# Second bias of a mixture's experts: from a matmul in the combination to an addition as a result leaves PSUM

## The chip, the cores and the metric

The kernel runs on one core of a Trainium2 chip. The metric is the device time of one execution in microseconds (us). A core has a matrix engine (TensorE, PE in the rows, PEld its weight loads), VectorE (DVE), ScalarE (ACT), GpSimd (POOL), and SyncE (SP), which here only issues DMAs. The DMA engines are 16 and are shared by all queues. Results of matmuls land in PSUM, everything else is held in SBUF, and tensors in DRAM are reached by DMA.

## The reference

A graph network over 3,125 nodes of 256 features and 50,000 edges. Its parts follow each other, each added to x: three graph convolutions, a mixture of 16 experts, a graph attention, a mixture of 8 experts. The change touches the two mixtures. The second one is, cut to what matters:

```
logits = xf @ gate_w + gate_b
probs = softmax(logits)
top2_vals, top2_idx = top_k(probs, 2)
for each expert e:                       # cw is 0 but for the two chosen experts
    h = gelu(xf @ w1[e] + b1[e])
    y = h @ w2[e] + b2[e]
    acc = acc + cw[:, e] * y
x = x + acc
```

The first mixture has relu in place of gelu, weights its two experts by a softmax over their two logits, adds the result to the normed input, and ends in a layer norm with gamma and beta. For every node the output is x + w0 * (y0 + b2[e0]) + w1 * (y1 + b2[e1]); where the bias is added is free.

## The kernel before, in words

A mixture runs in stages, each a block that every engine leaves together: moments and gate scores; `choose` (two experts and two weights for each node, VectorE alone); a sort that groups the node rows by expert into chunks of 128; `experts`; and `combine`. There are 64 chunks in the first mixture (`moe0`) and 56 in the second (`moe1`), each with one expert, whose number lies in `moe.owner`. The nodes form 25 tiles of 128; the last has 53 rows.

`experts` (L1763): GpSimd gathers the rows of a chunk from DRAM, six chunks ahead (L1791). TensorE turns them (L1864), multiplies by the first weights (L1879), ScalarE adds the first bias and applies the function (L1817), TensorE multiplies by the second weights (L1890), VectorE copies the 128x256 result from PSUM to one of four buffers `y` (L1852), and GpSimd scatters it to the table `y_table` in DRAM (L1801), where the two results of a node lie side by side. VectorE's program goes by pairs of chunks: two copies of weights (L1835), two of turned rows (L1831), two of results. SyncE has no program in this stage.

`combine` (L1896): SyncE and ScalarE fetch `y_table` back (L1919), one DMA of 256 KB for each tile, in five pieces of five tiles; pieces 0, 2, 4 by SyncE and 1, 3 by ScalarE, each piece with a semaphore. For each tile TensorE turns the tile's row of the table `moe.combine` (each node's weight for every expert, zeros but for two; L1962), ScalarE copies that to SBUF (L1953), TensorE multiplies it by all second biases (L1972, two passes of 32-bit data), and VectorE adds the product to x (L1992), then the two weighted results (L1982, twice). In `moe0` the base is not x but a normed row that ScalarE makes for each tile (L1942). In `moe1` SyncE writes the output after every fifth tile (L1929), and at the end four tiles (L1932) and the last 53 rows (L1934). `moe.combine` is built in `choose` by five instructions of VectorE (L1754 to L1756).

The order on each engine is the order in which the code is written; engines wait for each other by semaphores only.

Of the kernel before, what the change touches and what calls it, by code (L numbers as in the profile page):

```python
# [14 lines left out]

# [11 lines left out]
ALU = mybir.AluOpType  # L27
# [1600 lines left out]
class Moe:  # L1628


    def __init__(self, k, ctx, name, experts, chunks, gate_w, gate_b, w1, b1, w2, b2):
        sb = lambda n, s, d=F32: ctx.enter_context(k.nc.sbuf_tensor(f"{name}_{n}", s, d))
        self.name, self.e, self.c = name, experts, chunks
        self.gate_w, self.gate_b, self.w1, self.b1, self.w2, self.b2 = gate_w, gate_b, w1, b1, w2, b2
        self.gate = sb("gate", [P, 2, experts])
        self.gate_bias = sb("gate_bias", [P, experts])
        self.score = sb("score", [P, TILES, experts])
        self.b1_t = sb("b1_t", [P, experts, FF // P])
        self.b2_sb = sb("b2_sb", [experts, D])
        self.weight = sb("weight", [P, TILES, 2])  # L1640
        self.combine = sb("combine", [P, TILES, experts])
# [25 lines left out]
def load_small(k, eng, moe):  # L1667
    with k.nc.allow_non_contiguous_dma(reason="the bias of a hidden unit goes to the unit's partition"):
        eng.dma_start(moe.gate[:], moe.gate_w.rearrange("(k p) e -> p k e", p=P)).then_inc(moe.small, 16)
        eng.dma_start(moe.gate_bias[:], moe.gate_b.partition_broadcast(P)).then_inc(moe.small, 16)  # L1670
        eng.dma_start(moe.b1_t[:].rearrange("p e f -> p (e f)"),
                      moe.b1.rearrange("e (f p) -> p (e f)", p=P)).then_inc(moe.small, 16)
        eng.dma_start(moe.b2_sb[:], moe.b2[:, :]).then_inc(moe.small, 16)


SMALL_LOADS = 64
# [10 lines left out]
def choose(k, moe, softmax_first, key, node, valid, loads):  # L1687
# [8 lines left out]
    with ctx:  # L1696
        top, which = sb("top", [P, TILES, 8]), sb("which", [P, TILES, 8], U32)
        ids, tmp, peak, node_f = sb("ids", [P, TILES, 2]), sb("tmp", [P, TILES, e]), sb("peak", [P, TILES]), sb("node_f", [P, TILES, 2])
# [19 lines left out]
        def _(dve):  # L1718
# [44 lines left out]
def experts(k, moe, xn_table, y_table, func):  # L1763
# [6 lines left out]
    with ctx:  # L1770
# [8 lines left out]
        AHEAD = 6  # L1779
        all_w1, all_w2 = (k.big[:, j * moe.e * 1024:(j + 1) * moe.e * 1024].rearrange("p (e w) -> p e w", w=1024)  # L1780
# [3 lines left out]
        block = ctx.enter_context(nc.Block())  # L1784

# [36 lines left out]
        def _(dve):  # L1822
# [18 lines left out]
            for i in range(turns):  # L1841
                mine = owners(k, dve, moe.owner, i * U + 2, U, moe.e - 1)
                for pair in range(0, U, 2):
# [4 lines left out]
                    for r in (pair, pair + 1):  # L1848
# [3 lines left out]
                        dve.tensor_copy(y[:, r % Y, :], ps[:, 6 + r % 2, 0:D]).then_inc(y_ready, 1)  # L1852
# [43 lines left out]
def combine(k, moe, y_table, result, add_norm, out=None):  # L1896
# [3 lines left out]
    nc, ps = k.nc, k.ps  # L1900
    e = moe.e
    ctx, sem, sb = phase(k, moe.name + "_combine")
    with ctx:  # L1903
        got = room(k, 0, [TILES, 2 * D])[0]
        cw_t, part = sb("cw_t", [e, 3, P]), sb("part", [P, 3, D])
        flipped, cw_back, biased, parted, first_added, summed = (
            sem(n) for n in ("flipped", "cw_back", "biased", "parted", "first_added", "summed"))
        fetched = [sem(f"fetched{j}") for j in range(RING)]
        if add_norm:
            xn, shift, shift_ready, xn_ready = sb("xn", [P, 2, D]), sb("shift", [P, TILES]), sem("shift_ready"), sem("xn_ready")  # L1910
# [3 lines left out]
        pieces = [range(j * RING, (j + 1) * RING) for j in range(RING)]  # L1914
# [7 lines left out]
        def _(sp):  # L1922
            for j in range(0, RING, 2):
                fetch(sp, j)
# [13 lines left out]
        def _(act):  # L1938
            def normed(t):
                if t >= 2:  # L1940
                    act.wait_ge(parted, t - 1)
                act.activation(xn[:, t % 2, :], k.x[:, t, :], ACT.Identity, bias=shift[:, t:t + 1],  # L1942
                               scale=k.rstd[:, t:t + 1]).then_inc(xn_ready, 1)

            for j in range(1, RING, 2):
# [11 lines left out]
        @block.tensor  # L1957
        def _(pe):
            def flip(t):
                if t >= 3:  # L1960
                    pe.wait_ge(cw_back, t - 2)
                pe.transpose(ps[0:e, t % 3, 0:P], moe.combine[:, t, :], k.ident[:]).then_inc(flipped, 1)  # L1962

            flip(0)
            flip(1)
            for t in range(TILES):
                if t + 2 < TILES:
                    flip(t + 2)
                pe.wait_ge(cw_back, t + 1)
                if t >= 3:  # L1970
                    pe.wait_ge(parted, t - 2)
                pe.matmul(ps[:, 3 + t % 3, 0:D], cw_t[:, t % 3, :], moe.b2_sb[:], start=True, stop=True).then_inc(biased, 1)  # L1972

        @block.vector
        def _(dve):
# [5 lines left out]
            def add(t, j, to):  # L1981
                return dve.scalar_tensor_tensor(to, got[:, t, j * D:(j + 1) * D], weight[:, 2 * t + j:2 * t + j + 1],  # L1982
                                                part[:, t % 3, :], ALU.mult, ALU.add)

            for n in range(TILES + 2):
                if n < TILES:
                    if add_norm:
                        dve.wait_ge(xn_ready, n + 1)
                    dve.wait_ge(biased, n + 1)
                    if n >= 3:  # L1990
                        dve.wait_ge(summed, n - 2)  # L1991
                    dve.tensor_tensor(part[:, n % 3, :], xn[:, n % 2, :] if add_norm else k.x[:, n, :], ps[:, 3 + n % 3, 0:D],  # L1992
                                      ALU.add).then_inc(parted, 1)
                if 0 <= n - 1 < TILES:
                    if (n - 1) % RING == 0:
                        dve.wait_ge(fetched[(n - 1) // RING], 16 * RING)
                    dve.wait_ge(parted, n)
                    add(n - 1, 0, part[:, (n - 1) % 3, :]).then_inc(first_added, 1)
                if n >= 2:
                    dve.wait_ge(first_added, n - 1)  # L2000
                    add(n - 2, 1, result[:, n - 2, :]).then_inc(summed, 1)
# [389 lines left out]
```

## Time and profile before

| | us |
|---|---|
| median of 3 runs | 2750.4 (2750.37 to 2750.7) |
| profiled execution, its own time | 2751.99 |
| its span | 2750.2 |
| `choose` of moe0, first L1754 to L1757 | 1342.97 to 1346.01 |
| `choose` of moe1, first L1754 to L1757 | 2422.69 to 2424.70 |
| combine of moe0, first fetch to VectorE's last result | 1656.03 to 1699.93 |
| combine of moe1, first fetch to VectorE's last result | 2700.16 to 2743.72 |

The profiled execution took 1.8 us more than its span, and 1.6 us more than the median of the runs. A timeline row gives start, duration, engine, line, operation, output and inputs, the count of merged instructions, and in brackets how long the engine had been idle and what released it. "q" after an engine's name is its sequencer (ACTq and SPq issue DMAs). In a row of a stretch, the busy time of an engine stands beside the number of its instructions; DMA share is the mean over the 16 DMA engines.

### The profile page before, as it was taken

The numbers are of one execution on the slowest core, as the hardware profiler recorded it, in microseconds if no ns is written. First come the engines' busy times: TensorE is split into PE (matmuls) and PEld (weight loads), VectorE is DVE, ScalarE is ACT, GpSimd is POOL, SyncE is SP. The second block draws the span as 40 slices with busy tenths as digits, with TensorE's granted clock in tenths as the row PEclk, the third lists the DMA queues.
The fourth block names the chain that finished last, engine by engine and source line by source line (L and its number), as shares of the span: only waits on it lengthen the run. The fifth ranks groups of instructions, "written<-read, shape, count | busy, mean of one in ns | idle before, by whom it ended". The sixth has DMA issues, their size and how long they took to land. (4 is left out here: it accounts for less than half of the span.)

```text
span 2750.2 us, 46104 instructions
## 1 busy us (share of the span) xinstructions
PE 2215.3 (81%) x12837; PEld 1592.5 (58%) x12838; DVE 1647.8 (60%) x4987; ACT 771.9 (28%) x2118; POOL 1234.6 (45%) x1235
## 2 busy tenths in 40 slices
PE   5899888769999999997469995377878886329996
PEld 2222333348886667665459992366767674329993
DVE  7999999982332323223564436657777777773335
ACT  0299677441211110000233322211111110223331
POOL 0277100007744773772055552077777775125550
PEclk7699999969999999998579995668787878559996
DMA  3000122163334434322612222041111110102224
GB/s 78 1 1 1 58 94 91 65 178 99 107 103 121 120 91 132 96 72 80 227 41 71 71 63 97 18 149 30 30 30 30 30 30 17 44 8 69 67 68 150
DMA packets 230506, 201.09 MB, mean 73 GB/s; under 512 B 48298, under 2 KB 203390, under 8 KB 230360
## 3 DMA queue, kind: packets, MB, share of 16 engines
q1 hardware_dynamic: 158664, 131.01, 15.4%
q0 software_dynamic: 38816, 48.30, 6.8%
q10 hardware_dynamic: 32880, 19.99, 2.3%
q8 instruction: 72, 1.18, 0.2%
q14 instruction: 74, 0.61, 0.1%
HBM read 136.81 MB, written 61.88 MB: 72 GB/s over the span
## 5 line engine op out<-in xcount | busy, mean ns | idle before, releaser
L2136 POOL DMA_INDIRECT gat_sum_msg<-gat_table,gat_sum_idx x416 | 392.9, 944 | 197.8 <-issue 123.7
L1202 POOL DMA_INDIRECT order_packed<-edges,order_at x416 | 398.1, 957 | 144.7 <-issue 135.9
L1260 PE MATMUL ps<-big 128*128 128x384 f16 (+1 forms) x2700 | 415.6, 314 | 0.6 <-DMA big<-big 0.6
L1260 PEld LDWEIGHTS ps<-big 128*128 128x128 bf16 x2700 | 263.8, 98 | 145.3 <-DMA big<-big 1.0
L2170 PE MATMUL ps<-big,gat_sum_hot 128*128 128x260 f32 x832 | 265.1, 474 | 90.0 <-DVE big L2226 89.8
L2170 PEld LDWEIGHTS ps<-big,gat_sum_hot 128*128 128x128 f32 x832 | 182.4, 235 | 153.8 <-DVE big L2226 123.4
L850 PE MATMUL ps<-big 128*128 128x400 f16 x992 | 211.9, 339 | 34.3 <-DVE big L820 20.0
L1879 PEld LDWEIGHTS ps<-moe_experts_x_t,moe_experts_w 128*128 128x128 f32 x1920 | 226.9, 194 | 4.9 <-issue 1.9
L1879 PE MATMUL ps<-moe_experts_x_t,moe_experts_w 128*128 128x128 f32 x1920 | 227.5, 278 | 1.1 <-DVE moe_experts_x_t L1831 1.1
L1254 PE MATMUL ps<-big 128*128 128x257 bf16 x1875 | 219.0, 276 | 7.6 <-DVE big L1372 4.1
L1890 PE MATMUL ps<-big,moe_experts_hid_t 128*128 x960 | 217.8, 380 | 3.8 <-ACT moe_experts_hid_t L1817 3.8
L2226 DVE TENSOR_TENSOR big<-big,ps 128x260 f32 x416 | 176.8, 425 | 67.6 <-issue 30.4
L1817 ACT ACTIVATE moe_experts_hid_t<-ps,moe_b_t 128x128 f32<-128x128 f32 x480 | 136.1, 370 | 284.6 <-PE ps L1879 284.5
L1801 POOL DMA_INDIRECT y_table<-moe_experts_y,moe_target x120 | 126.3, 1052 | 188.2 <-DVE moe_experts_y L1852 168.4
L1254 PEld LDWEIGHTS ps<-big 128*128 128x128 f16 x1875 | 184.1, 98 | 38.4 <-issue 5.6
L822 DVE TENSOR_SCALAR big<-iota_h,slots_number 128x800 f16<-128x800 f16 x496 | 205.9, 415 | 0.0
L1890 PEld LDWEIGHTS ps<-big,moe_experts_hid_t 128*128 128x128 f32 x960 | 177.9, 190 | 26.9 <-issue 5.4
L732 POOL TENSOR_SCALAR big<-iota_h,big 125x128 bf16<-125x128 f16 x100 | 120.7, 1213 | 160.5 <-DVE big L673 112.9
L1835 DVE COPY moe_experts_w<-big 128x1024 f32 x124 | 92.3, 744 | 155.9 <-PE ps L1879 155.9
L850 PEld LDWEIGHTS ps<-big 128*128 128x128 f16 x992 | 95.4, 96 | 151.1 <-issue 107.4
L2104 ACT COPY big<-ps 128x512 f32<-128x512 f32 x104 | 57.2, 587 | 341.7 <-PE ps L2153 341.7
L1791 POOL DMA_INDIRECT moe_experts_rows<-xn_table,moe_slot x124 | 121.2, 977 | 45.2 <-issue 36.9
(402 smaller groups left out, 3461.0 us busy)
## 6 DMA issues: line engine op xcount, KB each, us to landing
big<-counts SPq DMA_DIRECT2D x105, 480.0 KB, 3.8
counts<-big SPq DMA_DIRECT2D x100, 200.0 KB, 1.9
big<-in_L_ffn_w SPq DMA_DIRECT2D x8, 2048.0 KB, 13.7
pieces<-big ACTq DMA_DIRECT2D x75, 192.0 KB
big<-counts SPq DMA_DIRECT2D x30, 320.0 KB, 3.2
big<-in_L_ffn_W SPq DMA_DIRECT2D x4, 2048.0 KB, 18.2
big<-y_table SPq DMA_DIRECT2D x28, 256.0 KB, 7.1
order_packed<-edges,order_at POOLq DMA_INDIRECT x416
```

The costliest lines, as they stand in the source:

```text
L822: dve.tensor_scalar(numbers[:, n % (2 * batch), 0:GROUP], k.iota_h[:, 0:GROUP], s.number[:, n:n + 1], None, ALU.is_equal).then_inc(number_ ...
L850: last = pe.matmul(flat[:, bass.ds(here[n % batch] + j * 512, width)], rows[:, n // batch % 2, n % batch, :], numbers[:, n % (2 * batch), ...
L1202: pool.indirect_dma_start(out=slots.packed[:, c:c + 1], out_offset=None, in_=edges[:, :], in_offset=bass.IndirectOffsetOnAxis(ap=slots.at[ ...
L1254: last = pe.matmul(sums(jj, i, width), adj[:, jj % 2, w, i * P:(i + 1) * P], part[:, 0, q, w, 0:width], start=(first and q == 0), stop=(fi ...
L1260: last = pe.matmul(sides(jj, half, width), part[:, n % 2, q, w, half * P:(half + 1) * P], adj[:, jj % 2, w, 0:width], start=(first and q = ...
L1801: pool.indirect_dma_start(out=y_table[:, :], out_offset=bass.IndirectOffsetOnAxis(ap=moe.target[:, n:n + 1], axis=0), in_=y[:, n % Y, :], ...
L1817: last = act.activation(hid_t[:, r % 2, f * P:(f + 1) * P], ps[:, 4 + r % 2, f * P:(f + 1) * P], func, bias=moe.b1_t[:, bass.ds(mine[r], 1 ...
L1879: last = pe.matmul(ps[:, 4 + r % 2, f * P:(f + 1) * P], w1[:, r % 2, h * FF + f * P:h * FF + (f + 1) * P], x_t[:, r % 2, h * P:(h + 1) * P ...
L1890: last = pe.matmul(ps[:, 6 + r % 2, 0:D], hid_t[:, r % 2, f * P:(f + 1) * P], w2[:, :, f * D:(f + 1) * D], start=(f == 0), stop=(f == KF - 1))
L2136: pool.indirect_dma_start(out=msg[:, g, c, :], out_offset=None, in_=table[:, :], in_offset=bass.IndirectOffsetOnAxis(ap=idx[:, g, c:c + 1] ...
L2170: pe.matmul(sums[c], hot[:, g, c, :], val[:, g % 2, c, :], start=True, stop=True).then_inc(summed, 1)
L2226: dve.tensor_tensor(here, here, sums[c], ALU.add).then_inc(added, 1)
```

## The change

The matmuls of `combine` and what served them go: the table `moe.combine` and its five instructions in `choose`, the load of all second biases (`b2_sb`), the turning, the copy and the product of each tile. In their place `experts` gets a program on SyncE: for each chunk it reads the expert's number, and loads that expert's row of 256 biases onto all 128 partitions (128 KB), into one of four buffers; from the fifth chunk on, it first waits until the result four chunks back has been formed. VectorE's copy of a result becomes an addition of that buffer, and waits for its load too.

`combine` keeps two instructions a tile on VectorE, and, in `moe0`, one on ScalarE with four buffers instead of two. Results are fetched in seven pieces of 1, 2, 3, 4, 5, 5, 5 tiles; SyncE has pieces 0, 2, 4, 6 (14 tiles) and ScalarE 1, 3, 5 (11 tiles). VectorE now waits for a piece before the tile's first addition.

```diff
 def choose(k, moe, softmax_first, key, node, valid, loads):
-            number = k.iota_f[:, 0:e].unsqueeze(1).to_broadcast(wide)
-            for j in range(2):
-                out = moe.combine[:] if j == 0 else tmp[:]
-                link(dve.tensor_tensor(out, number, ids[:, :, j:j + 1].to_broadcast(wide), ALU.is_equal))
-                link(dve.tensor_tensor(out, out, moe.weight[:, :, j:j + 1].to_broadcast(wide), ALU.mult))
-            link(dve.tensor_tensor(moe.combine[:], moe.combine[:], tmp[:], ALU.add))
 def experts(k, moe, xn_table, y_table, func):
+        b2, b2_got = sb("b2", [P, Y, D]), [sem(f"b2_got{r}") for r in range(Y)]
+        @block.sync
+        def _(sp):
+            for i in range(turns):
+                mine = owners(k, sp, moe.owner, i * U, U, moe.e - 1)
+                for r in range(U):
+                    n = i * U + r
+                    if n >= Y:
+                        sp.wait_ge(y_ready, n - Y + 1 + 2)
+                    sp.dma_start(b2[:, n % Y, :], moe.b2[bass.ds(mine[r], 1), :].rearrange("e d -> (e d)").partition_broadcast(P)
+                                 ).then_inc(b2_got[n % Y], 16)
...
-                        dve.tensor_copy(y[:, r % Y, :], ps[:, 6 + r % 2, 0:D]).then_inc(y_ready, 1)
+                        dve.wait_ge(b2_got[r % Y], 16 * ((i * U + r) // Y + 1))
+                        dve.tensor_tensor(y[:, r % Y, :], ps[:, 6 + r % 2, 0:D], b2[:, r % Y, :], ALU.add).then_inc(y_ready, 1)
 def combine(k, moe, y_table, result, add_norm, out=None):
-        fetched = [sem(f"fetched{j}") for j in range(RING)]
+        sizes = [1, 2, 3, 4, 5, 5, 5]
+        firsts = list(itertools.accumulate(sizes, initial=0))
+        pieces = [range(firsts[j], firsts[j + 1]) for j in range(len(sizes))]
+        fetched = [sem(f"fetched{j}") for j in range(len(pieces))]
...
-        pieces = [range(j * RING, (j + 1) * RING) for j in range(RING)]
@@ ScalarE
-            for t in range(TILES):
-                act.wait_ge(flipped, t + 1)
-                if t >= 3:
-                    act.wait_ge(biased, t - 2)
-                act.copy(cw_t[:, t % 3, :], ps[0:e, t % 3, 0:P]).then_inc(cw_back, 1)
-                if add_norm:
-                    normed(t)
+                for t in range(TILES):
+                    if t >= AHEAD:
+                        act.wait_ge(first_added, t - AHEAD + 1)
+                    act.activation(xn[:, t % AHEAD, :], k.x[:, t, :], ACT.Identity, bias=shift[:, t:t + 1],
+                                   scale=k.rstd[:, t:t + 1]).then_inc(xn_ready, 1)
@@ TensorE: the whole program of the stage goes
@@ VectorE
-            for n in range(TILES + 2):
+            for n in range(TILES + 1):
                 if n < TILES:
+                    if n in firsts:
+                        j = firsts.index(n)
+                        dve.wait_ge(fetched[j], 16 * sizes[j])
                     if add_norm:
                         dve.wait_ge(xn_ready, n + 1)
-                    dve.wait_ge(biased, n + 1)
-                    if n >= 3:
-                        dve.wait_ge(summed, n - 2)
-                    dve.tensor_tensor(part[:, n % 3, :], xn[:, n % 2, :] if add_norm else k.x[:, n, :], ps[:, 3 + n % 3, 0:D],
-                                      ALU.add).then_inc(parted, 1)
...
+                    add(n, 0, xn[:, n % AHEAD, :] if add_norm else k.x[:, n, :]).then_inc(first_added, 1)
+                if n >= 1:
+                    dve.wait_ge(first_added, n)
+                    add(n - 1, 1, result[:, n - 1, :]).then_inc(summed, 1)
```

Three places show how this stands on the engines. The first is VectorE in the second mixture's `choose`, from the two weights on to the end of the block; before:

```order
L1742 COPY moe_weight<-moe_choose_top 128x50
L1754 TENSOR_TENSOR moe_combine<-iota_f,moe_choose_ids 128x200
L1755 TENSOR_TENSOR moe_combine<-moe_combine,moe_weight 128x200
L1754 TENSOR_TENSOR moe_choose_tmp<-iota_f,moe_choose_ids 128x200
L1755 TENSOR_TENSOR moe_choose_tmp<-moe_choose_tmp,moe_weight 128x200
L1756 TENSOR_TENSOR moe_combine<-moe_combine,moe_choose_tmp 128x200
L1757 TENSOR_SCALAR moe_key<-moe_choose_ids 128x50
```

After the change the same stretch, with the line numbers of the changed file:

```order
L1740 COPY moe_weight<-moe_choose_top 128x50
L1749 TENSOR_SCALAR moe_key<-moe_choose_ids 128x50
L1751 CAST moe_choose_node_f<-moe_node 128x50
L1752 TENSOR_SCALAR moe_valid<-moe_choose_node_f 128x50
L1694 UNCONDITIONAL_BRANCH
```

Five instructions are gone and nothing takes their place.

The second is VectorE from the last result of the second mixture's experts into its combination; before, where `ps` is PSUM, `big` holds the fetched results and `x_sb` is x:

```order
L1852 COPY moe_experts_y<-ps 128x256 x2
L1770 UNCONDITIONAL_BRANCH
L1974 UNCONDITIONAL_BRANCH
L1992 TENSOR_TENSOR moe_combine_part<-x_sb,ps 128x256 x2
L1982 SCALAR_TENSOR_TENSOR moe_combine_part<-big,moe_weight,moe_combine_part 128x256
L1992 TENSOR_TENSOR moe_combine_part<-x_sb,ps 128x256
L1982 SCALAR_TENSOR_TENSOR moe_combine_part<-big,moe_weight,moe_combine_part 128x256
L1982 SCALAR_TENSOR_TENSOR x_sb<-big,moe_weight,moe_combine_part 128x256
```

After the change, where `moe_experts_b` is the buffer of second biases:

```order
L1839 COPY moe_experts_w<-big 128x1024
L1835 COPY moe_experts_x_t<-ps 128x256 x2
L1857 TENSOR_TENSOR moe_experts_y<-ps,moe_experts_b 128x256 x2
L1762 UNCONDITIONAL_BRANCH
L1955 UNCONDITIONAL_BRANCH
L1963 SCALAR_TENSOR_TENSOR x_sb<-big,moe_weight,x_sb 128x256 x50
L1907 UNCONDITIONAL_BRANCH
```

Three instructions a tile have become two, and none of them reads PSUM; the copy of a result has become an addition at the same place.

The third is SyncE from the last load of the first mixture's weights on; before:

```order
L1657 DMA big<-in_L_ffn_w 128x16x256
L434 UNCONDITIONAL_BRANCH
L1921 UNCONDITIONAL_BRANCH
L1919 DMA big<-y_table 128x512 x14
L1919 DMA big<-y_table 53x512
```

After the change, the start of the stage of the experts on SyncE:

```order
L1656 DMA big<-in_L_ffn_w 128x16x256
L435 UNCONDITIONAL_BRANCH
L1779 UNCONDITIONAL_BRANCH
L420 TENSOR_LOAD moe_owner
L1787 ISA
L1787 DMA moe_experts_b<-in_L_ffn_b 128x256
```

The last two rows come once for each chunk, and the load of eight experts' numbers (L420) once for eight chunks, all of them ahead of the fetches of the combination, of which SyncE now has 14 instead of 15.

## Rows read from the trace of the kernel before

**Rows 1.** the chain that ended last: start us, us, engine and line.
```profile
by line: PE ps L1972 1.0%; PE ps L1962 0.2%; ACTq L1919 0.2%; DVE x_sb L1982 0.1%; DVE moe_combine_part L1982 0.1%; DVE moe_combine_part L1992 0.0%; issue 0.0%; DVEq L1903 0.0%; ACT moe_combine_cw_t L1953 0.0%; DVEq L1991 0.0%
2705.45 1.22 PE ps L1972 x2
...
2737.49 1.16 PE ps L1972 x2
```

**Rows 2.** second combination, timeline: start us, us, engine, line, operation, idle before and releaser.
```profile
2700.16 7.01 SPq L1919 DMA_DIRECT2D big<-y_table  x15
...
2735.77 0.42 DVE L1992 TENSOR_TENSOR moe_combine_part<-x_sb,ps 128x256 f32<-128x256 f32 x1 [0.24 <-PE ps L1972]
...
2737.23 0.42 DVE L1992 TENSOR_TENSOR moe_combine_part<-x_sb,ps 128x256 f32<-128x256 f32 x1 [0.24 <-PE ps L1972]
...
2742.44 0.48 DVE L1982 SCALAR_TENSOR_TENSOR moe_combine_part<-big,moe_weight,moe_combine_part 128x256 f32<-128x256 f32 x1
2742.84 0.88 DVE L1982 SCALAR_TENSOR_TENSOR x_sb<-big,moe_weight,moe_combine_part 128x256 f32<-128x256 f32 x2
2743.74 0.37 SPq L1932 DMA_DIRECT2D out_x<-x_sb  x1
```

**Rows 3.** first combination, timeline, same columns.
```profile
1656.04 4.95 ACTq L1919 DMA_DIRECT2D big<-y_table  x10
...
1661.25 0.60 ACT L1942 ACTIVATE moe_combine_xn<-x_sb,moe_combine_shift,rstd 128x256 f32<-128x256 f32 x1
...
1699.05 0.88 DVE L1982 SCALAR_TENSOR_TENSOR big<-big,moe_weight,moe_combine_part 128x256 f32<-128x256 f32 x2
```

**Rows 4.** stretches of time: length, busy per engine, PEclk, DMA share, GB/s.
```profile
core 0: us, PE busy (x) PEld busy (x) DVE busy (x) ACT busy (x) POOL busy (x), PEclk, DMA share, GB/s
1672.00:1673.00 1.00, 1.00 (x3) 0.20 (x2) 0.75 (x3) 0.67 (x2) 0.00 (x0) 0.50 1.04 402
1673.00:1674.00 1.00, 1.00 (x3) 0.50 (x2) 1.00 (x3) 0.61 (x2) 0.00 (x0) 0.50 0.35 133
...
1677.00:1678.00 1.00, 1.00 (x3) 0.58 (x3) 0.75 (x3) 0.28 (x2) 0.00 (x0) 0.50 0.03 10
...
1700.00:1740.00 40.00, 0.00 (x0) 0.00 (x0) 35.68 (x107) 1.51 (x2) 13.67 (x1) 0.50 0.00 0
...
2721.00:2722.00 1.00, 1.00 (x3) 0.58 (x3) 0.76 (x3) 0.25 (x1) 0.00 (x0) 0.50 0.07 25
...
2723.00:2724.00 1.00, 1.00 (x2) 0.39 (x2) 0.90 (x3) 0.25 (x1) 0.00 (x0) 0.50 0.02 7
```

**Rows 5.** stretches of 0.5 us at the end, same columns.
```profile
2744.50:2745.00 0.50, 0.00 (x0) 0.00 (x0) 0.00 (x0) 0.00 (x0) 0.00 (x0) 0.50 0.63 225
...
2748.00:2748.50 0.50, 0.00 (x0) 0.00 (x0) 0.00 (x0) 0.00 (x0) 0.00 (x0) 0.50 0.07 25
```

**Rows 6.** choice of experts, VectorE, timeline.
```profile
1342.97 0.57 DVE L1754 TENSOR_TENSOR moe_combine<-iota_f,moe_choose_ids 128x400 f32<-128x400 f32 x1
...
1346.01 0.19 DVE L1757 TENSOR_SCALAR moe_key<-moe_choose_ids 128x50 int32<-128x50 f32 x1
...
2422.69 0.37 DVE L1754 TENSOR_TENSOR moe_combine<-iota_f,moe_choose_ids 128x200 f32<-128x200 f32 x1
...
2424.70 0.19 DVE L1757 TENSOR_SCALAR moe_key<-moe_choose_ids 128x50 int32<-128x50 f32 x1
```

**Rows 7.** experts' stage of the first mixture, columns as in Rows 4.
```profile
1410.00:1640.00 230.00, 230.00 (x1602) 217.57 (x1601) 92.16 (x184) 70.71 (x248) 123.24 (x121) 1.00 0.23 70
```

**Rows 8.** two VectorE lines: ns min/median/max, first and last start.
```profile
L1852 DVE COPY moe_experts_y<-ps x120: 423/424/426, 1416.7 to 2693.6; 128x256 f32<-128x256 f32 x120
...
L1992 DVE TENSOR_TENSOR moe_combine_part<-moe_combine_xn,ps x25: 420/421/422, 1662.7 to 1697.5; 128x256 f32<-128x256 f32 x25
```

**Rows 9.** DMA issues: queue, count, KB each, median us to landing.
```profile
xn_table<-moe_gate_xn SPq DMA_DIRECT2D x25, 128.0 KB, 1.7
...
conv_b<-in_L_gnn_b SPq DMA_DIRECT2D x3, 128.0 KB, 5.2
```

More of the change, by code:

```diff
@@ L16 @@
+import itertools
 from contextlib import ExitStack
@@ L1638, in __init__ @@
         self.b1_t = sb("b1_t", [P, experts, FF // P])
-        self.b2_sb = sb("b2_sb", [experts, D])
         self.weight = sb("weight", [P, TILES, 2])
-        self.combine = sb("combine", [P, TILES, experts])
         self.slot, self.target = sb("slot", [P, chunks + 8], I32), sb("target", [P, chunks], I32)
@@ L1672, in load_small @@
                       moe.b1.rearrange("e (f p) -> p (e f)", p=P)).then_inc(moe.small, 16)
-        eng.dma_start(moe.b2_sb[:], moe.b2[:, :]).then_inc(moe.small, 16)
-SMALL_LOADS = 64
+SMALL_LOADS = 48
 def load_beside(block, jobs):
@@ L1697, in choose @@
         top, which = sb("top", [P, TILES, 8]), sb("which", [P, TILES, 8], U32)
[L1698 removed]
+        ids, peak, node_f = sb("ids", [P, TILES, 2]), sb("peak", [P, TILES]), sb("node_f", [P, TILES, 2])
         chain, numbered, ready, powered = sem("chain"), sem("numbered"), sem("ready"), sem("powered")
@@ L1896, in combine @@
 def combine(k, moe, y_table, result, add_norm, out=None):
-    nc, ps = k.nc, k.ps
-    e = moe.e
+    nc = k.nc
     ctx, sem, sb = phase(k, moe.name + "_combine")
@@ L1904, in combine @@
         got = room(k, 0, [TILES, 2 * D])[0]
-        cw_t, part = sb("cw_t", [e, 3, P]), sb("part", [P, 3, D])
-        flipped, cw_back, biased, parted, first_added, summed = (
-            sem(n) for n in ("flipped", "cw_back", "biased", "parted", "first_added", "summed"))
-        fetched = [sem(f"fetched{j}") for j in range(RING)]
+        first_added, summed = sem("first_added"), sem("summed")
+        sizes = [1, 2, 3, 4, 5, 5, 5]
+        firsts = list(itertools.accumulate(sizes, initial=0))
+        pieces = [range(firsts[j], firsts[j + 1]) for j in range(len(sizes))]
+        assert firsts[-1] == TILES
+        fetched = [sem(f"fetched{j}") for j in range(len(pieces))]
         if add_norm:
-            xn, shift, shift_ready, xn_ready = sb("xn", [P, 2, D]), sb("shift", [P, TILES]), sem("shift_ready"), sem("xn_ready")
+            AHEAD = 4
+            xn, shift, shift_ready, xn_ready = sb("xn", [P, AHEAD, D]), sb("shift", [P, TILES]), sem("shift_ready"), sem("xn_ready")
         block = ctx.enter_context(nc.Block())
@@ L1922, in _ @@
         def _(sp):
-            for j in range(0, RING, 2):
+            for j in range(0, len(pieces), 2):
                 fetch(sp, j)
@@ L1938, in _ @@
         def _(act):
[L1939 to L1945, printed above, removed]
+            for j in range(1, len(pieces), 2):
                 fetch(act, j)
@@ L1948, in _ @@
                 act.wait_ge(shift_ready, 2)
-            for t in range(TILES):
-                act.wait_ge(flipped, t + 1)
-                if t >= 3:
-                    act.wait_ge(biased, t - 2)
-                act.copy(cw_t[:, t % 3, :], ps[0:e, t % 3, 0:P]).then_inc(cw_back, 1)
-                if add_norm:
-                    normed(t)
[L1957 to L1972, printed above, removed]
+                for t in range(TILES):
[3 more added lines that the diff above has]
+                                   scale=k.rstd[:, t:t + 1]).then_inc(xn_ready, 1)
         @block.vector
@@ L1979, in _, with add @@
                 dve.tensor_scalar(shift[:], shift[:], -1.0, None, ALU.mult).then_inc(shift_ready, 1)
-            def add(t, j, to):
-                return dve.scalar_tensor_tensor(to, got[:, t, j * D:(j + 1) * D], weight[:, 2 * t + j:2 * t + j + 1],
-                                                part[:, t % 3, :], ALU.mult, ALU.add)
-            for n in range(TILES + 2):
+            def add(t, j, base):
+                return dve.scalar_tensor_tensor(result[:, t, :], got[:, t, j * D:(j + 1) * D], weight[:, 2 * t + j:2 * t + j + 1],
+                                                base, ALU.mult, ALU.add)
+            for n in range(TILES + 1):
                 if n < TILES:
+                    if n in firsts:
+                        j = firsts.index(n)
+                        dve.wait_ge(fetched[j], 16 * sizes[j])
                     if add_norm:
                         dve.wait_ge(xn_ready, n + 1)
-                    dve.wait_ge(biased, n + 1)
-                    if n >= 3:
-                        dve.wait_ge(summed, n - 2)
-                    dve.tensor_tensor(part[:, n % 3, :], xn[:, n % 2, :] if add_norm else k.x[:, n, :], ps[:, 3 + n % 3, 0:D],
-                                      ALU.add).then_inc(parted, 1)
[L1994 to L2001, printed above, removed]
+                    add(n, 0, xn[:, n % AHEAD, :] if add_norm else k.x[:, n, :]).then_inc(first_added, 1)
+                if n >= 1:
+                    dve.wait_ge(first_added, n)
+                    add(n - 1, 1, result[:, n - 1, :]).then_inc(summed, 1)
 def add_scaled_norm(k, y):
```

## The prediction

> **What bounds the kernel now.** I read the chain of waits first. Where the program ends, it lies on TensorE's product with the second biases (L1972) from 2705.45 to 2738.65, and only the last microseconds on VectorE [rows 1]. The timeline of the second combination says why: from one L1992 of VectorE to the next there are 1.46 us, each waiting 0.24 us for TensorE [rows 2]. So a tile costs 1.46 us, TensorE's time, though VectorE's own three instructions need less. The reader should see two more things there: two results of L1982 in a row take 0.88 us together and one alone 0.48, so they follow each other at 0.40 [rows 2]; and VectorE's last result is at 2742.84 + 0.88 = 2743.72, when SyncE's last stores are issued. The first combination ends its VectorE work at 1699.05 + 0.88 = 1699.93 [rows 3].
>
> Then the stretches of time, for what is waiting underneath. All 16 DMA engines move 402 GB/s until about 1673.3 (a third of the slice from 1673 at full rate); from there a share of 0.07 or less and 25 GB/s, one engine of 16, until 1677.4 in the first combination, and until 2723.3 in the second [rows 4]. That lone engine carries the last tile, of 53 rows. PEclk is 0.50 in all these rows, TensorE's lower level, 1.2 GHz. In the stage of the experts TensorE is busy for 230.00 of 230 us with 1602 instructions at PEclk 1.00 [rows 7]: a chunk has 26 of them (16 products with the first weights, 8 with the second, 2 turns), so 61.6 chunks at 3.73 us each, and nothing off TensorE costs time there.
>
> **Choice of experts.** The five instructions stand in a chain on VectorE, each waiting for the one before, and all other engines wait for the block's end. They take 1346.01 - 1342.97 = 3.04 us and 2424.70 - 2422.69 = 2.01 us [rows 6]. What follows, on VectorE too, starts as much earlier. Term: -5.05 us, at most; if something else held the block's end, less, but no row shows that.
>
> **Load of all second biases.** Two small DMAs of the first stage go, far from any end. Nothing.
>
> **Stage of the experts.** The addition reads PSUM and SBUF as L1992 does, which takes 420 ns, and the copy takes 424 [rows 8]. So 120 instructions cost the same. The 120 loads are new, on SyncE, which had nothing to do there. Each is issued when the result four chunks back is formed, some 4 x 3.73 = 14.9 us ahead of its use. Stores of the same 128 KB in rows of 1 KB on the same queue land in 1.7 us, and loads of a row onto all partitions, with the program's first big loads ahead of them, in 5.2 [rows 9]. Both are far under 14.9. At 402 GB/s a load is 0.33 us of all DMA engines every 3.73 us, on top of a share of 0.23 [rows 7]; GpSimd's gathers run chunks ahead and take that. If the cover failed, queued behind the waiting addition on VectorE would be the next pair's copies of weights, and TensorE for them. I take 0; the bounds are 0 and about +1 for the stage's first chunks.
>
> **Arrival of the pieces.** In both combinations 24 tiles of 256 KB are 6.29 MB, at 402 GB/s 15.65 us; they end at 1673.3, so the stream starts at 1657.65, 1.6 us after the first issue T (1656.04 and 2700.16) [rows 2 to 4]. A tile is 0.65 us of all engines, and 1.30 while both queues have work. Counting tiles of each queue, the seven pieces land at T + 2.9, 4.2, 6.8, 9.4, 13.3, 15.9 (SyncE's 1st, ScalarE's 2nd, SyncE's 4th, ScalarE's 6th, SyncE's 9th, ScalarE's 11th tile), and the seventh, which has the 53 rows, at T + 21.4.
>
> **First combination.** ScalarE issues 11 fetches instead of 10, at 0.495 each [rows 3], so until 1661.5; its first normed row is ready 0.60 later, at 1662.1. From then on it needs at most 0.60 a tile, and VectorE 2 x 0.40 = 0.80: VectorE bounds. It starts tile 1 at 1662.8, and tile n at 1662.8 + 0.80(n - 1): tile 6 at 1666.8 (landed 1665.4), tile 10 at 1670.0 (1669.3), tile 15 at 1674.0 (1672.0), tile 20 at 1678.0 (1677.4). The last instruction starts at 1682.0 and ends at 1682.5. Term: 1682.5 - 1699.93 = -17.4 us. The stall on TensorE goes; what is late next is VectorE itself. TensorE's absence costs nothing after it: its clock was at the lower level throughout, and from 1700 to 1740 it does nothing in any case [rows 4].
>
> **Second combination.** No ScalarE here. Tile 0 starts at 2703.1, tile 1 at 2704.4, tile 3 at 2707.0; 6 would be ready at 2709.4 and waits to 2709.6; 10 would be ready at 2712.8 and waits to 2713.5; 15 at 2717.5, 20 at 2721.5 against a landing at 2721.6. VectorE ends at 2721.6 + 4.0 + 0.5 = 2726.1, 17.6 us earlier than 2743.72.
>
> The stores don't follow all the way. Before, the lone engine ran until T + 21.4 in the first combination and until 2723.3, which is T + 23.1, in the second: 1.7 us more, which at 25 GB/s is 40 KB, its sixteenth of the first 640 KB store, queued behind the 53 rows. Now four such stores are issued by 2722, so that engine has 4 x 1.7 = 6.6 us of them behind 2721.6, until 2728.2. The last two stores used to start moving about 2744.65, 0.9 after their issue [rows 5]; they would now at 2727.0, and on that engine at 2728.2. It also sets the end, as 53 rows are alone again at 25 GB/s [rows 5]. So 1.2 us are given back. Term: -16.4; bounds -17.6 (the engine that ends last is another one) and -15.2 (the excess is twice as long). The Trainium skill ("DMA: Bandwidth & Descriptors", "Why a DMA increments its semaphore by 16 and not by 1") states that a DMA is split over the largest number of engines up to 16 that divides its outermost size, and that these are the lowest-numbered ones. By that rule 53 rows, a prime, go to one engine, always the same; the trace's 25 GB/s and 0.07 agree for both directions. By it the 1.2 us are to be paid, without it they need not be.
>
> **The sum.** -5.05 - 17.4 - 16.4 = -38.85 us on 2751.99 for the profiled execution: 2713.1. The median of the runs stood 1.6 below that execution: 2750.4 - 38.85 = 2711.6 us.
>
> The unseen size is the step of 0.40 where VectorE does nothing but L1982's operation. Its nearest row has two in a row at 0.40; the other bound is the operation's own 0.48, if each waited for the last. I take 0.40, since each second addition waits for one that was issued three instructions earlier. At 0.48 a tile costs 0.96: +0.16 x 19 = 3.0 in the first combination (from tile 6 on), +0.16 x 15 = 2.4 in the second (from tile 10): +5.4. Another rule of the Trainium skill would make it cheaper ("VectorE: DVE Perf Modes", on the errata: 58 cycles and one per element at 0.96 GHz for operands in SBUF), an estimate of 0.33 us; the time would then fall to the landings and be about 1 to 3 us lower. The row with 0.40 decides.
>
> **Rivals.**
> (a) The step is 0.48 to 0.50: 2711.6 + 5.4 = 2717. For it: each instruction in place on the same data. Against: rows 2.
> (b) Transfers end the second combination, and the output's tail, more than I say: the seventh piece's semaphore comes 1 us behind the data in both, and the lone engine writes slower than it reads. +1 +1 +1: 2714.6. For it: the landing and VectorE's readiness for tile 20 stand 0.1 us and 0.6 us apart, so any delay there counts.
> (c) Slower than before. Place: VectorE's addition in `experts`, waiting for its bias load. The loads reuse four buffers, so four chunks take no less than a load's latency L plus the 0.42 of an addition. TensorE's 14.9 us are exceeded from L = 14.5; the gain of 38.85 over 120 chunks is 0.32 each, gone from L = 15.8 (4.05 us a chunk). At L = 17, 4.36 us a chunk, +75: 2787. For it: 128 reads of one 1 KB row, each time. Against: 1.7 and 5.2 us.
> (d) The change does less than it says: the extra DMAs hold up GpSimd's gathers and TensorE waits in some chunks. 0.1 us a chunk is +12: 2724. Against: the gathers' lead of several chunks and a DMA share of 0.23.
>
> **How the numbers follow.** Forecast 0.65, (a) 0.10, (b) 0.14, (c) 0.03, (d) 0.05, and 0.03 for a gain beyond my terms. The likeliest case's own range is 2709.5 to 2713.5. With (a) and (b) the range reaches to 2719, below it to 2708.5. A measurement of this kernel tells about 0.2% (5.5 us) from no change. Only (c) and a bad (d) give slower, 0.03, or the same, 0.01; faster 0.96.
>
> **What would show it.** In the profile after: VectorE's additions at 0.40 in both combinations with a wait for a landing at tiles 1, 3, 6, 10 of the second, and hardly any after; ScalarE's first normed row at 1658.5 (all is 3.0 us earlier there); TensorE with no instruction in either combination; L1857 at 420 ns and TensorE at 230 of 230 us in the experts' stage, no idle time that ends with a bias load; the last store 16.4 us nearer to the first fetch than now. I am wrong if TensorE shows idle time in the experts' stage, if VectorE's step is 0.48, or if the second combination's VectorE work lasts much over 26 us from the first fetch on.

## The result, and the profile after

The changed kernel takes 2719.86 us (median of 4 runs, 2719.3 to 2723.21), the kernel before on the same chip 2750.55 (4 runs). The ratio is 0.9887 with a 95% interval of 0.9875 to 0.99: faster by 30.7 us, 1.1%. The forecast was 2711.6 us with a range up to 2719.0, so the time lies 8.3 us above the one and 0.9 us outside the other. The sign came as forecast, and so did what happens in the two combinations; a fifth of the gain did not.

The page of the profile after, the span, each engine's busy time and the chain that ended last:

```profile
span 2718.3 us, 45938 instructions
PE 2150.1 (79%) x12687; PEld 1566.2 (58%) x12688; DVE 1625.4 (60%) x4927; ACT 761.2 (28%) x2068; POOL 1234.5 (45%) x1235
...
DVE x_sb L1963 0%; DMA big<-y_table 0%; SPq L1925 0%; DVEq L1907 0%
```

The chain no longer names TensorE: where [rows 1] had L1972, there is now VectorE's L1963 and the fetches. The second combination, timeline (start us, us, engine, line, operation, idle before and releaser), which answers to [rows 2], stands below three rows of the first one, which answer to [rows 3]:

```profile
1656.89 5.64 ACTq L1925 DMA_DIRECT2D big<-y_table  x11
...
1662.58 4.70 ACT L1952 ACTIVATE moe_combine_xn<-x_sb,moe_combine_shift,rstd 128x256 f32<-128x256 f32 x9 [14.60 <-issue]
...
1682.40 0.88 DVE L1963 SCALAR_TENSOR_TENSOR big<-big,moe_weight 128x256 f32<-128x256 f32 x2
...
2685.22 6.80 SPq L1925 DMA_DIRECT2D big<-y_table  x14
...
2688.59 0.48 DVE L1963 SCALAR_TENSOR_TENSOR x_sb<-big,moe_weight,x_sb 128x256 f32<-128x256 f32 x1 [9.55 <-DMA big<-y_table]
2690.25 1.67 DVE L1963 SCALAR_TENSOR_TENSOR x_sb<-big,moe_weight,x_sb 128x256 f32<-128x256 f32 x4 [1.18 <-DMA big<-y_table]
2693.00 2.46 DVE L1963 SCALAR_TENSOR_TENSOR x_sb<-big,moe_weight,x_sb 128x256 f32<-128x256 f32 x6 [1.08 <-DMA big<-y_table]
...
2695.80 3.26 DVE L1963 SCALAR_TENSOR_TENSOR x_sb<-big,moe_weight,x_sb 128x256 f32<-128x256 f32 x8 [0.33 <-DMA big<-y_table]
2699.46 12.36 DVE L1963 SCALAR_TENSOR_TENSOR x_sb<-big,moe_weight,x_sb 128x256 f32<-128x256 f32 x31 [0.41 <-DMA big<-y_table]
2711.85 0.37 SPq L1938 DMA_DIRECT2D out_x<-x_sb  x1
```

The growing runs (1, 4, 6, 8, 31 instructions) are the growing pieces: each run begins with a wait for a landing, and after the fifth there is no wait at all. In the last, 31 instructions of 0.48 take 12.36, so one follows another by (12.36 - 0.48) / 30 = 0.396 us. VectorE ends at 2711.82, 26.6 us after the first fetch; before it took 2743.72 - 2700.16 = 43.6. In the first combination it ends at 1683.28, 26.4 us after its first fetch (SyncE's, 1656.87), before 43.9.

So the two combinations gave what was forecast. The loss is where the sum had a zero. The start of the first mixture's experts, after the change, timeline:

```profile
1398.42 1.00 POOL L1795 DMA_INDIRECT moe_experts_rows<-xn_table,moe_slot  x1 [4.06 <-POOLq L435]
1398.42 1.95 SPq L1787 DMA_DIRECT2D moe_experts_b<-in_L_ffn_b  x4
...
1404.76 0.66 PE L1869 MATMUL ps<-ident,moe_experts_rows 128*128 128x128 f32 x2 [9.29 <-DMA moe_experts_rows<-xn_table,moe_slot]
...
1408.20 0.66 PE L1869 MATMUL ps<-ident,moe_experts_rows 128*128 128x128 f32 x2 [2.77 <-DMA moe_experts_rows<-xn_table,moe_slot]
...
1409.41 5.95 PE L1884 MATMUL ps<-moe_experts_x_t,moe_experts_w 128*128 128x128 f32 x32 [0.55 <-DVE moe_experts_x_t L1835]
```

The same place before the change, same columns:

```profile
1403.82 0.99 POOL L1791 DMA_INDIRECT moe_experts_rows<-xn_table,moe_slot  x1 [4.07 <-SPq L1770]
...
1406.74 0.66 PE L1864 MATMUL ps<-ident,moe_experts_rows 128*128 128x128 f32 x2 [5.86 <-DMA moe_experts_rows<-xn_table,moe_slot]
...
1409.23 5.27 PE L1879 MATMUL ps<-moe_experts_x_t,moe_experts_w 128*128 128x128 f32 x32 [0.55 <-DVE moe_experts_x_t L1831]
```

From the first gather to the first product with weights there were 1409.23 - 1403.82 = 5.41 us and are now 1409.41 - 1398.42 = 10.99. SyncE issues four loads of bias rows in the same 2 us in which GpSimd issues its first two gathers, and TensorE then waits 9.29 and 2.77 us for those gathers. The stage's start has lost 5.6 us; in the second mixture 5.47 have become 9.36, 3.9 more. The DMA issues of these starts (queue, count, KB each, median us to landing); first after the change, from 1398 to 1412, and, behind the dots, from 1440 to 1640, in the middle of the stage:

```profile
moe_experts_b<-in_L_ffn_b SPq DMA_DIRECT2D x4, 128.0 KB, 5.7
moe_experts_rows<-xn_table,moe_slot POOLq DMA_INDIRECT x7, 6.2
...
moe_experts_b<-in_L_ffn_b SPq DMA_DIRECT2D x54, 128.0 KB, 3.2
y_table<-moe_experts_y,moe_target POOLq DMA_INDIRECT x54, 3.3
moe_experts_rows<-xn_table,moe_slot POOLq DMA_INDIRECT x53, 3.8
```

and before the change, 1403 to 1413:

```profile
moe_experts_rows<-xn_table,moe_slot POOLq DMA_INDIRECT x7, 2.8
```

A gather at the start landed 2.8 us after its issue before, 6.2 after. How little the DMA engines moved meanwhile is in the stretches after the change (length, busy per engine, PEclk, DMA share, GB/s), the third of which is the middle of the stage and answers to [rows 7]:

```profile
1400.00:1402.00 2.00, 0.00 (x0) 0.00 (x0) 0.00 (x0) 0.00 (x0) 1.61 (x2) 0.50 0.52 73
1402.00:1404.00 2.00, 0.00 (x0) 0.00 (x0) 0.00 (x0) 0.00 (x0) 1.47 (x2) 0.50 0.48 131
1418.00:1650.00 232.00, 232.00 (x1616) 219.28 (x1615) 93.16 (x186) 70.70 (x248) 123.66 (x122) 1.00 0.36 103
```

Four loads and two or three gathers are in flight, and 73 GB/s move, then 131; [rows 4] have 402 where plain tiles are fetched. The DMA share is only 0.52 and 0.48 meanwhile, so on the mean the DMA engines are busy for half of the time. In the middle of the stage TensorE is busy for 232.00 of 232 us as before, although a gather now takes 3.8 us: there the lead of several chunks does hide it. At the start there is no lead.

The ledger of the spans (after minus before, 2718.3 - 2750.2 = -31.9), by marks that both traces have:

| stretch | forecast | found |
|---|---|---|
| up to the first choice of experts | 0 | -2.0 |
| the two choices | -5.05 | -3.0, -2.0 |
| the sorts after them | 0 | -0.4, -0.3 |
| start of the experts, first mixture | 0 | +6.3 (5.6 of waiting, 0.7 of slower products) |
| start of the experts, second mixture | 0 | +3.5 |
| first combination | -17.4 | -17.5 |
| between it and the second choice | 0 | +0.5 |
| second combination with the output's end | -16.4 | -17.0 |

The 0.7 are the first 32 products, which run while TensorE's granted clock rises from its lower level (PEclk 0.86 in the microsecond from 1412 before the change, still 0.57 in the one from 1413 after it): 5.27 us before, 5.95 after, and between 5.3 and 6.7 in the experiments, without a pattern that I could name. The second start's +3.5 are 3.9 us of waiting less 0.4 behind the first product.

### The profile page after: what moved, and what is told of

Its sections match the earlier page's. It is cut to its first block and busy times, and to the rows that moved or that the text cites. A ratio compares the mean times of both kernels' runs of the same rounds, so it can differ in the third digit from the quotient of the medians.

```text
span 2718.3 us, 45938 instructions
## 1 busy us (share of the span) xinstructions
PE 2150.1 (79%) x12687; PEld 1566.2 (58%) x12688; DVE 1625.4 (60%) x4927; ACT 761.2 (28%) x2068; POOL 1234.5 (45%) x1235
## 5 line engine op out<-in xcount | busy, mean ns | idle before, releaser
L823 DVE TENSOR_SCALAR big<-iota_h,slots_number 128x800 f16<-128x800 f16 x496 | 217.6, 439 | 0.0
L2137 PEld LDWEIGHTS ps<-big 128*128 128x128 f32 x832 | 124.6, 233 | 33.8 <-issue 32.0
## 6 DMA issues: line engine op xcount, KB each, us to landing
big<-in_L_ffn_W SPq DMA_DIRECT2D x4, 2048.0 KB, 17.4
```

Of the source, the lines that this page charges most:

```text
L823: dve.tensor_scalar(numbers[:, n % (2 * batch), 0:GROUP], k.iota_h[:, 0:GROUP], s.number[:, n:n + 1], None, ALU.is_equal).then_inc(number_ ...
```

## The experiments

Two theories on the missing 8 us. **A**: the burst of bias loads at a stage's start holds up the gathers beside it, and nothing else was missed. Its rival: the time is lost elsewhere, in the loads of the whole stage or in stages that the change does not touch. If A holds there are again two: **A1**, the loads are slow because each of them reads one row of 1 KB 128 times; **A2**, any four loads beside the first gathers would do the same.

**Burst moved behind the first products** (late). SyncE waits before its first load until the first experts' inputs are turned, so the gathers of the start are alone.

```diff
+            sp.wait_ge(flip_x, U + 2)
             for i in range(turns):
```

> The changed kernel, but SyncE issues no bias load of a stage of the experts before the rows of its first two chunks have been turned. In the changed kernel these two gathers landed about 5.6 us (first mixture) and 3.9 us (second) later, counted from their issue, than before the change. Theory A, the first four bias loads hold up the first gathers: TensorE's first product (L1884) comes 5.5 us after GpSimd's first gather again instead of 11.0 and 9.4, and the kernel takes 2719.9 - 9.4 = 2710.5 us. Theory B, the gathers are late for another reason (the sort's last results, GpSimd itself, the stage's start): no change, 2719.9. Theory C, the loads are only moved: the first additions now wait for a bias that needs 5.7 us, the gain is under 3 us, 2717 or more.

Measured: 2712.02 us (2710.56 to 2712.89), the kernel before beside it 2752.68; ratio 0.985 (0.9834 to 0.9867), a gain of 40.7 us. The timeline of the first start:

```profile
1398.56 1.00 POOL L1796 DMA_INDIRECT moe_experts_rows<-xn_table,moe_slot  x1 [4.06 <-POOLq L435]
...
1401.49 0.66 PE L1870 MATMUL ps<-ident,moe_experts_rows 128*128 128x128 f32 x2 [5.88 <-DMA moe_experts_rows<-xn_table,moe_slot]
...
1403.92 6.54 PE L1885 MATMUL ps<-moe_experts_x_t,moe_experts_w 128*128 128x128 f32 x32 [0.55 <-DVE moe_experts_x_t L1836]
1404.14 9.44 SPq L1788 DMA_DIRECT2D moe_experts_b<-in_L_ffn_b  x5
```

From gather to product 1403.92 - 1398.56 = 5.36 us, in the second mixture 5.43: the values of before. The loads still take 5.2 us each, but no addition waits for one: all 120 waits of VectorE's addition end with TensorE, so theory C is out. The 120 loads are the same, and TensorE is busy for 224.00 us from 1416 to 1640, so they cost nothing in the rest of that stage. A holds, and with one line the kernel comes to 2712.0, beside a forecast of 2711.6. That the two are so close is in part luck, since about 2 us were gained before the first choice, which no term of the forecast has.

**Distinct rows instead of one** (distinct). The load takes 128 different rows of 1 KB, so the experts' second biases are left out of this kernel's result.

```diff
-  moe.b2[bass.ds(mine[r], 1), :].rearrange("e d -> (e d)").partition_broadcast(P)
+  xn_table[bass.ds(mine[r], P), :]
```

> The changed kernel, but each bias load reads 128 different rows of 1 KB of the normed input's table instead of 128 times the row of one expert; the second biases in the output are therefore not the experts'. Number, size, queue and moment of the loads are unchanged. Theory A1, reading one and the same row 128 times is what makes the loads slow (in the first 7 us about 72 packets of 1 KB a microsecond over all engines, 75 to 90 GB/s): four loads are 512 KB, 1.3 us at 402 GB/s, the gathers are late by 1 to 1.5 us, TensorE's first product stands about 6.5 to 7 us after the first gather, a load lands in about 2 to 3 us instead of 5.7, the kernel takes about 2712. Theory A2, any load of SyncE beside GpSimd's gathers does this (the two kinds of queue on the same engines): as the changed kernel, 2719.9 and 11.0 us.

Measured: 2713.4 us (2712.99 to 2715.77), ratio 0.986 (0.9843 to 0.9876). Its DMA issues from 1396 to 1414 and two stretches, 1398 to 1402:

```profile
moe_experts_b<-xn_table SPq DMA_DIRECT2D x5, 128.0 KB, 2.0
moe_experts_rows<-xn_table,moe_slot POOLq DMA_INDIRECT x7, 3.1
```

```profile
1398.00:1400.00 2.00, 0.00 (x0) 0.00 (x0) 0.00 (x0) 0.00 (x0) 1.40 (x2) 0.50 0.65 193
1400.00:1402.00 2.00, 0.66 (x2) 0.29 (x2) 0.42 (x2) 0.00 (x0) 1.69 (x2) 0.50 0.76 227
```

As many loads, of as many bytes, at the same moment: they land in 2.0 us instead of 5.7, the gathers in 3.1 instead of 6.2, 193 and 227 GB/s flow where it was 73 and 131, and gather to product takes 6.07 and 6.47 us instead of 10.99 and 9.36. So A1: of the 5.6 us, 0.7 are left with distinct rows, of the 3.9, 1.0.

**Another tensor, one row** (one_row). The same as the last, with one row of xn_table read 128 times, to tell the repetition from the place where the biases lie. The experts' second biases are left out here too.

```diff
-  moe.b2[bass.ds(mine[r], 1), :].rearrange("e d -> (e d)").partition_broadcast(P)
+  xn_table[bass.ds(mine[r], 1), :].rearrange("e d -> (e d)").partition_broadcast(P)
```

> As the kernel with 128 different rows of the normed input's table for each load, but one row of that table, read 128 times; the second biases in the output are not the experts'. It holds the tensor fixed and changes only whether the rows are one or many. Theory A1, one row read 128 times is slow wherever it lies: the first loads land in 5.7 us (with many rows 2.0), later ones in 3.2 (2.0), the first product of TensorE stands 9.4 to 11 us after the first gather (6.1 and 6.5). Theory A3, the tensor of biases is slow to read and the repetition is harmless: 2.0 us and 6.1 to 6.5 as with many rows.

Measured: 2719.67 us in one run; 11.71 and 8.58 us from gather to product. Its DMA issues from 1396 to 1404:

```profile
moe_experts_b<-xn_table SPq DMA_DIRECT2D x4, 128.0 KB, 5.7
moe_experts_rows<-xn_table,moe_slot POOLq DMA_INDIRECT x5, 7.3
```

5.7 us again, and 3.3 in the middle of the stage, where distinct rows of the same tensor took 2.0. It is the repetition, not the tensor. One run says little on the kernel's time; the landings are what it is for.

**No loads at all** (none). The four buffers are cleared once and added; the experts' second biases are left out.

```diff
-        @block.sync
-        def _(sp):
-            ... (the loop of loads)
+            dve.memset(b2[:], 0.0).then_inc(b2_got[0], 1)
+            dve.wait_ge(b2_got[0], 1)
```

> The changed kernel without any of the 120 bias loads: VectorE adds four buffers of zeros, so the second biases of the experts are missing from the output. It bounds what the loads cost altogether. My theory now: the loads cost only at the two starts of the experts' stage, TensorE is the bound for the rest, so this is as fast as the kernel whose loads begin after the first turned rows, which stood at 0.985 of the kernel before (10 us under the changed one): 0.985, 5.4 us to the first product. Rival: the loads beside gathers and scatters cost something in each chunk too, then this is clearly under 0.985 (each 0.1 us a chunk is 12 us or 0.4%).

Measured: 2711.19 us (2710.98 to 2712.58), ratio 0.9853 (0.9837 to 0.987); 5.41 and 5.71 us at the starts. The interval is nearly that of the kernel with the late burst. What the 120 loads can be seen to cost is at the two starts; what is left after moving them is too small to tell from intervals of 0.16% (4.5 us).

**The changed kernel once more** (again), on the same chip as the last two kernels above (one_row, none) and the last one below (both).

> The changed kernel itself once more, on the chip of the next three, so that they can be set beside it. Its ratio to the kernel before should be 0.989 again; from GpSimd's first gather to TensorE's first product 11.0 and 9.4 us, if the late start belongs to the kernel and not to one execution.

Measured: 2719.78 us (2719.54 to 2722.56), the kernel before 2751.98; ratio 0.9886 (0.9869 to 0.9902), and 11.07 and 9.47 us at the starts. The result and its cause repeat.

**Even pieces** (five). The fetches in five pieces of five tiles again, with all else of the change.

```diff
-        sizes = [1, 2, 3, 4, 5, 5, 5]
+        sizes = [RING] * RING
```

> The changed kernel with the results fetched in five pieces of five tiles as before the change, each still waited for ahead of its first tile. It measures what the small first pieces bring. By the landings of the changed kernel (T + 3.4, 5.0, 7.8, 10.6, 14.2) a first piece of five tiles of SyncE lands at about T + 8.9. My theory, VectorE is the bound once it has begun, and starts late: in the second combination it begins 5.5 us later and then runs 25 tiles at 0.79 without a wait, ending at T + 28.9 instead of 26.6 (+2.3); in the first it begins at T + 8.9 instead of 6.4 (+2.5). Sum +4.8: 2724.7. Rival, the transfers set the end of both anyway (the last tile lands at T + 21.4): +1 or less, 2720 to 2721.

Measured: 2727.32 us (2725.16 to 2728.29), ratio 0.9905 (0.9888 to 0.9922), a gain of 25.4 us against 30.7 and 32.2 with growing pieces. The timeline of its second combination:

```profile
2691.24 7.48 SPq L1925 DMA_DIRECT2D big<-y_table  x15
...
2700.16 19.88 DVE L1963 SCALAR_TENSOR_TENSOR x_sb<-big,moe_weight,x_sb 128x256 f32<-128x256 f32 x50 [15.10 <-DMA big<-y_table]
```

One wait, for 8.9 us from the first fetch on, and then 50 instructions without a gap, to 28.8 us after it instead of 26.6; in the first combination 29.0 instead of 26.4. So the growing pieces are worth 2.2 + 2.6 = 4.8 us, though VectorE starts 5.5 us earlier with them in the second one (3.4 against 8.9): 3.0 us of that it spends waiting for pieces two to five. The gains differ by 5.3 and 6.8 us, and the intervals of the ratios overlap, so the 4.8 rest on the traces; the rest stands in stretches that the pieces don't touch (up to the first choice, graph attention), and was not pursued.

**The last store cut** (split). The last tile's 53 rows go out as 48 and 5.

```diff
-  sp.dma_start(out[(TILES - 1) * P:NODES, :], result[0:LAST, TILES - 1, :])
+  sp.dma_start(out[(TILES - 1) * P:(TILES - 1) * P + 48, :], result[0:48, TILES - 1, :])
+  sp.dma_start(out[(TILES - 1) * P + 48:NODES, :], result[48:LAST, TILES - 1, :])
```

> The changed kernel with the output's last store, 53 rows, cut in two, of 48 and 5 rows. Theory A, 53 rows go to one DMA engine (25 GB/s, share 0.07 for 2.1 us at the end) and 48 rows to all 16: the end comes 1.5 to 2 us sooner, 2718.1. Theory B, the 25 GB/s is the rate of a short transfer's end, whatever its rows: no change or +0.4 for one more issue, 2720.

Measured: 2719.38 us (2718.73 to 2720.57), ratio 0.9878 (0.9862 to 0.9894). The end of its timeline, and two stretches of it:

```profile
2709.93 4.44 DVE L1964 SCALAR_TENSOR_TENSOR x_sb<-big,moe_weight,x_sb 128x256 f32<-128x256 f32 x11 [0.28 <-DMA big<-y_table]
...
2714.81 0.50 SPq L1940 DMA_DIRECT2D out_x<-x_sb  x1
2715.36 0.88 SPq L1941 DMA_DIRECT2D out_x<-x_sb  x1
```

```profile
2716.00:2716.50 0.50, 0.00 (x0) 0.00 (x0) 0.00 (x0) 0.00 (x0) 0.00 (x0) 0.50 0.97 354
2717.00:2717.50 0.50, 0.00 (x0) 0.00 (x0) 0.00 (x0) 0.00 (x0) 0.00 (x0) 0.50 0.30 90
```

VectorE ends at 2714.37 and the span at 2718.8, 4.4 us instead of 6.5: the lone engine at 25 GB/s sets the output's end, and cutting the store saves 2.05 us there. The whole time moved by less than its intervals can tell, because this kernel stood 2.5 us later before its second combination than the changed one did.

**Both repairs** (both). The wait of the first experiment and the cut of the last.

> The changed kernel with both things that paid when tried alone: bias loads only after the first two chunks' rows are turned (first product back at 5.4 us after the first gather, twice) and the last 53 rows stored as 48 and 5 (from VectorE's last result to the end 4.4 us instead of 6.5). If they add up: 0.985 of the kernel before less 2.0 us, 0.9843, some 2708.5 us beside 2750.5. Rival: other parts of the program move by 1 to 2 us between kernels and cover the 2 us, 0.985 to 0.986.

Measured: 2710.35 us (2708.78 to 2711.11), ratio 0.9847 (0.983 to 0.9863), against 2719.78 for the changed kernel on the same chip: 9.4 us less than it, 41.6 less than the kernel before. Starts of 5.41 and 5.47 us, 4.5 us from VectorE's end to the span's: both repairs work in the trace. It beats both kernels. Whether the cut of the store adds its 2 us to the whole time isn't shown: 0.9847 is hardly below the 0.985 of the wait alone, with intervals that overlap.

## Why the prediction was wrong

- **Choice of experts**, -5.05: -3.0 and -2.0. The chain of instructions was on the path, as [rows 6] said.
- **Addition for copy**, 0: L1857 takes 425 ns at the median, the copy took 424 [rows 8].
- **Stage of the experts**, "I take 0; the bounds are 0 and about +1": this step failed. It cost 9.8 us of span, where 9.5 us were spent waiting. Two sentences were wrong. "At 402 GB/s a load is 0.33 us of all DMA engines" took the price of a tile of distinct rows for a row onto all partitions. In the middle of the stage SyncE's packets have 15.8% of the DMA engines' time, 0.59 us a load (11.8% with distinct rows), and in the burst the packets of four loads of 128 KB run from 1399 to 1408, some 8 us where 402 GB/s would give 1.3. A kernel without the burst has all the time back, one with distinct rows most of it. And "GpSimd's gathers run chunks ahead and take that" is true once the stage runs; at the start the first gather is itself what TensorE waits for, and it was issued in the same microsecond as the burst. I checked the loads' latency against the addition that uses them (14.9 us of cover, which was enough) but not against the DMAs beside them. The 5.2 us of [rows 9] were put down to the program's first big loads ahead of them alone. The stretches of the trace of before at that very place give a hint of something else (same columns as above):

```profile
20.00:21.00 1.00, 1.00 (x4) 0.63 (x3) 1.00 (x8) 0.00 (x0) 0.00 (x0) 1.00 1.18 321
21.00:22.00 1.00, 1.00 (x4) 0.63 (x3) 1.00 (x7) 0.00 (x0) 0.00 (x0) 1.00 1.03 118
22.00:23.00 1.00, 1.00 (x4) 0.63 (x3) 1.00 (x7) 0.00 (x0) 0.00 (x0) 1.00 1.00 127
```

From 21 on, where the rows onto all partitions (`conv_b`, `gamma`, `beta`) follow the big loads in SyncE's queue, the DMA engines stay fully busy (1.03, 1.00) and move 118 and 127 GB/s instead of 321. This could have been read before, as a hint and no more: small packets run there too (42 of the 148 of the second stretch and 435 of the 552 of the third are under 512 bytes). It is also the low rate that comes back in the burst, and not the full share.

- **Rival (d)**, 0.05, had the mechanism ("the extra DMAs hold up GpSimd's gathers and TensorE waits") with the wrong place: it spread 0.1 us over each chunk, 12 us in all. The middle of the stage lost nothing; two starts lost 9.5.
- **First combination**, VectorE's end 26.5 us after the first fetch: 26.4, step 0.396 (rival (a), 0.48, is out).
- **Arrival of the pieces**, 2.9, 4.2, 6.8, 9.4, 13.3 after the first fetch: 3.4, 5.0, 7.8, 10.6, 14.2, each 0.5 to 1.2 late. It cost 26.6 instead of 25.9 at VectorE's end. Rival (b) had a late landing too, but at the seventh piece; here the fifth is the last one that VectorE waits for.
- **The output's end**, 1.2 us given back to a lone engine still writing: it did not come. From VectorE's end to the span's end it is 6.5 us both before and after. Between 2702 and 2707 stores already ran beside the last fetches, at 386 GB/s, and the earlier stores were through before the last ones moved. That the last 53 rows go at 25 GB/s was right, and the cut showed its price. These two misses, +0.7 and -1.2, partly cancel.
- **Not forecast and not settled**: the 2.0 us gained before the first choice, of which 1.2 are there by 37 us. The kernels here show 0.7 to 3.0 for it, with no relation to their edits; nothing was tried on it. Of the 8.3 us missed, 6.9 are between the profiled executions (2720.05 against 2713.1); the other 1.4 are that the runs before had their median 1.6 below their profiled execution and the runs after 0.2. The 6.9 are the 9.8 lost at the starts, less 2.9 in all other stretches of the ledger, most of it these 2.0 us. So it was luck that the time came out no further off.

Open too: why the second start loses 3.9 us and the first 5.6, and whether the gathers wait inside the DMA engines or at the memory that serves the repeated row. The Trainium skill ("DMA: Bandwidth & Descriptors", "Queues, rings and completion order") states that each DMA engine takes turns between the queues that have work for it and works off one packet of a queue before it changes. By that rule slow rows of SyncE's queue delay a gather of GpSimd's, though the queues are separate; the gathers' 6.2 against 3.1 us fit it. The trace has one thing more: the first packets of a gather come in the microsecond from 1402, 3.6 us or more after its issue (in the kernel with the late burst from 1400, less than 2.5 after), and in the three microseconds ahead of that SyncE's packets take 18%, 33% and 71% of the engines' time. So the gather was held up while the engines weren't full. No run here separates the two places.

## What to carry to other kernels

When a change adds DMAs, ask not only whether each lands before its use, but what else is in flight when the first of them are issued: at a stage's start nothing has a lead, and a burst there falls on the one transfer that all engines wait for. Price a load of one row onto all partitions by the GB/s that a trace shows where such loads run, and not by its bytes at the rate of plain tiles; the DMA share doesn't tell, as it was about 1.0 at 118 GB/s in this program's first stage and 0.52 at 73 GB/s in the burst. If such a load can't be avoided, let it wait until the stage's first inputs are in: one wait was worth about 8 us here.

## What the runs showed of the hardware

- Four loads of one 1 KB row onto 128 partitions in flight land in 5.7 us each, four loads of 128 distinct rows in 2.0; in steady work they land in 3.2 and 2.0. Together with gathers 73 and 131 GB/s move at the start against 193 and 227. The repetition decides, not the tensor.
- The delay reaches another queue: GpSimd's gathers beside them land in 6.2 to 7.3 us instead of 2.8 to 3.1.
- A store of 53 rows runs at 25 GB/s and a DMA share of 0.07, which is one engine of 16; cut into 48 and 5 it shortens the program's end by 2.05 us.
- On VectorE an operation on 128x256 float32 in SBUF lasts 0.48 us by itself and follows another at 0.396 where every second one needs the result of one issued three before it; 31 in a row confirm the two of [rows 2].
